# One more order for the four engines of a two-pass transformer block, with FP4 weight rounding placed earlier

### What is the reference?

```python
x = x + tanh(g_xattn[0]) * softplus_attention(ctx, ctx, layernorm(x), rel_bias)   # 16 heads, causal, divided by the row sum
x = x + tanh(g_ffn[0])   * moe(layernorm(x), gate_w, expert_w)                    # top 2 of 8 experts, 128x128 each
x = x + tanh(g_xattn[1]) * x_block(layernorm(x), ctx, ctx)
x = x + tanh(g_ffn[1])   * fp4_ffn(layernorm(x))

def x_block(Q, K, V):                       # one head
    X = layer_norm(Q + softmax(Q @ K.T / sqrt(128)) @ V)
    return layer_norm(relu(X @ W1 + b1) @ W2 + b2 + X)

def fp4_quant_dequant(a):                   # blocks of 16 along the row
    scale = max(abs(block)) / 6.0
    return grid[searchsorted(mid, abs(a / scale))] * sign(a) * scale

def fp4_linear(a, w):
    return fp4_quant_dequant(a) @ fp4_quant_dequant(w).T

def fp4_ffn(x):                             # 128 -> 352 -> 128
    return fp4_linear(silu(fp4_linear(x, w_gate)) * fp4_linear(x, w_up), w_down)
```

### Which lines change?

- `AHEAD_A` goes from 7 to 8 and `LAST2` falls by one: the first stages of the second pass (statistics A, `q2T`, its scores, `sm`) are done one tile further ahead of the rest, and the feed-forward stages (`v`, its FP4 rounding, `xqT`, the `up` and `down` matmuls) move one step forward. The rounds become 21 in place of 20. `AHEAD`, `AHEAD_B` and `AHEAD_C` stay.
- `WEIGHTS` goes from -2 to -4, and `ffn_w` is loaded ahead of the expert weights.
- On each engine the stages of a step have another order. GpSimd in the second pass: `x2b`, round, `vq`, `zg`, `x3`, `hq`, `lnD` (before: `vq`, `lnD`, `x2b`, round, `hq`, `zg`, `x3`). VectorE finishes the FP4 rounding of `h` in the step in which it begins, with that of `v` between. ScalarE does `xh` first in a step, then `q2`, `out_s`, `xxT`, `pr`, `hid`, `v`, `xqT`, `hm`, `q2s`, `prT`, `vm`, `hqT`, `th`, `q2T`, `zh` (before: `prT`, `zh`, `vm`, `xh`, `xxT`, `out_s`, `q2`, `q2T`, `hid`, `hqT`, `xqT`, `hm`, `v`, `pr`, `th`, `q2s`). TensorE in the second pass: `hqT`, gate, `q2T`, `up`, `down`, scores, `xhT`, `vatt`, `hid`, `xqT`, `z`, `prT`, `z`. In the first pass the two score matmuls, the expert matmuls and the logits trade places too. No instruction of a tile is added, removed or resized.

The diff, cut to the constants, the loads, the second pass on GpSimd, and the second pass on VectorE as it is after:

```diff
@@ -240,12 +240,12 @@
 
         FIRST1, LAST1 = -6, TILES - 1 + 1
         SETUP = -5
-        FIRST2, LAST2 = -8, TILES - 1 + 3
+        FIRST2, LAST2 = -9, TILES - 1 + 2
         AHEAD = 17
-        WEIGHTS = -2
+        WEIGHTS = -4
         CONSTS = 5 + E + 2
         QPARTS = ((0, 1), (1, 4), (4, TILES))
-        AHEAD_A, AHEAD_B, AHEAD_C = 7, 4, 3
+        AHEAD_A, AHEAD_B, AHEAD_C = 8, 4, 3
         ROUNDS = range(-max(AHEAD_A, AHEAD_B, AHEAD_C), TILES - min(AHEAD_A, AHEAD_B, AHEAD_C))
 
...
@@ -279,17 +279,16 @@
 
             sp.dma_start(kexp[:, 1, :, :].rearrange("p n c -> p (n c)"), keys[:, 1, :]).then_inc(keys_in[1], 16)
             load_values(0, 0)
-            sp.dma_start(weT[:, :, :], expertT).then_inc(sig["expert_in"], 16)
+            sp.dma_start(w4[:], ffn_w).then_inc(sig["w4_in"], 16)
             sp.dma_start(x_all[:, 4:TILES, :], x_rows[:, 4:TILES, :]).then_inc(sig["x_rest"], 16)
             load_values(1, 1)
+            sp.dma_start(weT[:, :, :], expertT).then_inc(sig["expert_in"], 16)
             for t in range(2, TILES):
                 p = t % 2
                 sp.wait_ge(keys_in[p], 8 * (t - p))
                 sp.dma_start(kexp[:, t, :, :].rearrange("p n c -> p (n c)"), keys[:, t, :]).then_inc(keys_in[p], 16)
                 sp.wait_ge(values_in[p], 8 * (t - p))
                 load_values(t, p)
-                if t == 2:
-                    sp.dma_start(w4[:], ffn_w).then_inc(sig["w4_in"], 16)
                 if t == 6:
                     sp.dma_start(kT_all[:, :, :], ctxT).then_inc(sig["kT_in"], 16)
                     sp.dma_start(ctx_all[:, :, :], ctx_rows).then_inc(sig["ctx_all_in"], 16)
...
@@ -411,33 +410,13 @@
                     pool.tensor_scalar(gain_h[:], tanh_g[:, 3:4], -1 / 12, None, ALU.mult).then_inc(sig["gains_ready"], 1)
...
-                yield 0.19
-                for t, p in tile(s + 1):
...
-                    unscaled(vq[:, p, :], vn[:, p, :], vs[:, p, 3, :], sig["v_xq"])
-                yield 0.46
-                for t, p in tile(s + 2):
...
-                    pool.tensor_tensor(lnD[:, p, 2:3], lnD[:, p, 1:2], neghalf[:, 0:1], ALU.pow).then_inc(sig["rstd3"], 1)
-                yield 0.66
+                yield 0.00
                 for t, p in tile(s + 3):
...
                     pool.tensor_tensor(x2b[:, p, :], x_all[:, t, :], tbeta[:], ALU.add).then_inc(sig["x2b_ready"], 1)
-                yield 0.67
+                yield 0.00
...
@@ -452,21 +431,43 @@
                     pool.tensor_tensor(norms[:, :, 2], norms[:, :, 1], neghalf[:, 0:3], ALU.pow).then_inc(sig["rstd2"], 1)
...
                     pool.tensor_tensor(norms[:, :, 3], norms[:, :, 0], norms[:, :, 2], ALU.mult).then_inc(sig["nmr2"], 1)
-                yield 0.67
+                yield 0.00
+                for t, p in tile(s + 2):
...
+                    pool.tensor_scalar(vs[:, p, 3, :], vs[:, p, 1, :], lnD[:, p, 2:3], None, ALU.mult).then_inc(sig["v_sm"], 1)
...
+                    unscaled(vq[:, p, :], vn[:, p, :], vs[:, p, 3, :], sig["v_xq"])
+                yield 0.51
+                for t, p in tile(s + 3):
...
+                    pool.tensor_tensor(zg[:, p, :], zh[:, p, :], tgamma[:], ALU.mult).then_inc(sig["zg_ready"], 1)
+                yield 0.79
+                for t, p in tile(s + 3):
...
+                    pool.tensor_tensor(x_all[:, t, :], zg[:, p, :], x2b[:, p, :], ALU.add).then_inc(sig["x3_ready"], 1)
+                yield 0.87
                 for t, p in tile(s):
...
                     unscaled(hq[:, p, 0:FF], hn[:, p, :], hs[:, p, 1, :], sig["h_xq"])
-                yield 0.96
-                for t, p in tile(s + 3):
...
-                    pool.tensor_tensor(zg[:, p, :], zh[:, p, :], tgamma[:], ALU.mult).then_inc(sig["zg_ready"], 1)
...
-                    pool.tensor_tensor(x_all[:, t, :], zg[:, p, :], x2b[:, p, :], ALU.add).then_inc(sig["x3_ready"], 1)
+                yield 1.00
+                for t, p in tile(s + 3):
...
+                    pool.tensor_scalar(lnD[:, p, 0:1], mvD[:, p, 0:1], -1.0, None, ALU.mult).then_inc(sig["nmr3"], 1)
...
+                    pool.tensor_tensor(lnD[:, p, 1:2], mvD[:, p, 1:2], eps[:, 0:1], ALU.add).then_inc(sig["ve3"], 1)
...
+                    pool.tensor_tensor(lnD[:, p, 2:3], lnD[:, p, 1:2], neghalf[:, 0:1], ALU.pow).then_inc(sig["rstd3"], 1)
...
-                if at(s, SETUP + 2):
-                    query_stats(2)
-                if at(s, SETUP + 3):
+                if at(s, SETUP + 5):
...
                     wq.scales()
                     wq.inverse()
                     wq.scaled()
+                if at(s, SETUP + 2):
+                    query_stats(2)
                 if at(s, WEIGHTS + 2):
                     wq.add()
                 if at(s, WEIGHTS + 3):
...
             def step2(s):
                 yield 0.00
+                for t, p in tile(s):
...
+                    dve.scalar_tensor_tensor(out=ha[:, p, :], in0=th[:, p, :], scalar=1.0, in1=Y[:, 0:FF], op0=ALU.add, op1=ALU.mult)\
...
+                yield 0.00
+                for t, p in tile(s + 9):
+                    row_stats(1, p, x_all[:, t, :], "x2_ready", t, "statsA")
+                yield 0.00
+                for t, p in tile(s):
...
+                    dve.tensor_tensor(hh_[:, p, :], ha[:, p, :], M0[:, 0:FF], ALU.mult).then_inc(sig["h_ready"], 1)
+                yield 0.00
+                for t, p in tile(s + 8):
+                    round_stats(1, t, p, "statsA", "mvA")
+                yield 0.00
+                for t, p in tile(s):
...
+                    fp4_h(t, p).largest()
+                yield 0.18
+                for t, p in tile(s + 5):
...
                     dve.tensor_tensor_reduce(out=sm[:, p, :], in0=T[:, P:2 * P], in1=same_batch[:], scale=-float(D) ** -0.5, scalar=-NEG,
...
+                yield 0.18
                 for t, p in tile(s + 2):
                     row_stats(0, p, x_all[:, t, :], "x3_ready", t, "statsD")
+                yield 0.18
                 for t, p in tile(s):
...
                     fp4_h(t, p).scales()
+                yield 0.26
                 for t, p in tile(s + 2):
...
                     dve.bn_aggr(mvD[:, p, :], st[1][:, p, 0, :]).then_inc(sig["mv3"], 1)
+                yield 0.37
                 for t, p in tile(s):
                     fp4_h(t, p).inverse()
+                yield 0.37
                 for t, p in tile(s + 4):
                     row_stats(2, p, S[:, 2, 384:512], "vatt_ready", t, "statsB")
+                yield 0.48
                 for t, p in tile(s):
                     fp4_h(t, p).scaled()
+                yield 0.48
                 for t, p in tile(s + 4):
...
                     dve.tensor_scalar(mvR[:, (t - AHEAD_B) % 2, 2, 3:4], soft[:, p, 1:2], -1e-6, soft[:, p, 1:2], ALU.mult, ALU.mult)\
...
                     round_stats(2, t, p, "statsB", "mvB")
+                yield 0.48
+                for t, p in tile(s + 2):
...
+                    fp4_v(t, p).largest()
+                yield 0.72
+                for t, p in tile(s + 3):
+                    row_stats(3, p, S[:, (1, 3)[p], 0:D], "z_ready", t, "statsC")
+                yield 0.72
+                for t, p in tile(s + 2):
...
+                    fp4_v(t, p).scales()
+                yield 0.72
                 for t, p in tile(s + 3):
                     round_stats(3, t, p, "statsC", "mvC")
+                yield 0.72
+                for t, p in tile(s + 2):
+                    fp4_v(t, p).inverse()
+                    fp4_v(t, p).scaled()
+                yield 0.72
+                for t, p in tile(s):
+                    fp4_h(t, p).add()
+                yield 0.74
+                for t, p in tile(s + 2):
+                    fp4_v(t, p).add()
+                yield 0.77
+                for t, p in tile(s):
+                    fp4_h(t, p).take_off()
+                yield 0.77
+                for t, p in tile(s + 2):
+                    fp4_v(t, p).take_off()
...
```

More of the change, by code:

```diff
@@ L516, in step1 @@
                     normed(xn[:, p, :], x_all[:, t, :], ln[0], p, 1, sig["xn_ready"])
-                yield 0.49
+                yield 0.76
+                for t, p in tile(s + 4):
+                    act.wait_ge(sig["y0_ready"], t + 1)
+                    act.wait_ge(sig["y1_ready"], t + 1)
+                    freed(act, sig["w_ready"], t, 2)
+                    act.activation(ex[:, p], y[:, p], ACT.Exp).then_inc(sig["exp_done"], 1)
+                yield 0.79
+                for t, p in tile(s + 1):
+                    act.wait_ge(sig["normT_ready"], t + 1)
+                    if from_(t, 2):
+                        act.wait_ge(sig["moe0_ready"], t - 1)
+                        act.wait_ge(sig["moe1_ready"], t - 1)
+                    act.activation(xT[:, p, :], S[:, 3, 0:P], ACT.Copy).then_inc(sig["xT_saved"], 1)
+                yield 0.79
                 for t, p in tile(s + 6):
@@ L532, in step1 @@
```

(109 more changed lines are left out.)

404 lines of the change are left out of this document (152 added, 252 removed).

### Where does the old version spend its time?

The page is one execution under the profiler, slowest core; times in us unless marked ns, Lnnn a source line. Parts: engine busy times, 40 slices in busy tenths (PEclk is TensorE's granted clock), DMA queues, the critical chain, the costliest instruction groups (busy, mean ns, idle before and its releaser), DMA issues.

```text
span 238.4 us, 4890 instructions
## 1 busy us (share of the span) xinstructions
PE 186.8 (78%) x1019; PEld 136.3 (57%) x1019; DVE 198.9 (83%) x810; ACT 173.0 (73%) x504; POOL 171.8 (72%) x416
## 2 busy tenths in 40 slices
PE   0684968789999999978676667888888888768563
PEld 0573756567776777656343354666666666555352
DVE  5388999999998999997556579999999999898870
ACT  4693588479998788766587878888887887765541
POOL 3205134487789777999979889999988999899511
PEclk9999799999999999999799979999999999997997
DMA  6998998700000000000000000000000000000000
GB/s 176 342 353 273 329 303 276 245 1 3 0 0 5 0 0 1 4 0 0 1 0 4 1 0 0 12 15 11 11 14 15 11 10 6 12 12 11 22 14 22
DMA packets 11148, 15.00 MB, mean 63 GB/s; under 512 B 1520, under 2 KB 6128, under 8 KB 10992
## 3 DMA queue, kind: packets, MB, share of 16 engines
q1 hardware_dynamic: 10688, 14.65, 19.0%
q10 hardware_dynamic: 432, 0.05, 0.1%
HBM read 13.65 MB, written 1.05 MB: 62 GB/s over the span
## 4 chain that ended last, share of the span: by engine, by line
DVE 25%; POOL 24%; PE 23%; issue 17%; ACT 8%; POOLq 1%; DMA 1%; DVEq 0%; ACTq 0%
PE Y L674 5%; POOL lnR L452 5%; PE S L666 4%; DVE y L942 3%; PE M L731 2%; PE S L800 2%; DVE x_all L937 2%; PE M L686 2%; POOL lnR L450 2%; ACT xxT L591 2%; POOL top L375 2%; DVE w L1062 2%; PE S L830 2%; POOL psum L390 1%; PE S L785 1%
## 5 line engine op out<-in xcount | busy, mean ns | idle before, releaser
L674 PE MATMUL Y<-vblk,w 128*128 128x72 f32 x256 | 34.7, 280 | 3.3 <-DVE w L1062 3.0
L666 PE MATMUL S<-qexp,kexp 128*128 128x128 f32 (+1 forms) x128 | 31.3, 373 | 5.7 <-ACT qexp L503 3.8
L674 PEld LDWEIGHTS Y<-vblk,w 128*128 128x128 f32 x256 | 31.1, 193 | 5.8 <-DVE w L1062 5.7
L666 PEld LDWEIGHTS S<-qexp,kexp 128*128 128x128 f32 x128 | 25.7, 217 | 14.9 <-issue 8.6
L942 DVE SCALAR_TENSOR_TENSOR y<-S,kneg,rab 128x256 f32<-128x256 f32 x64 | 23.6, 410 | 4.7 <-PE S L666 4.2
L937 DVE SCALAR_TENSOR_TENSOR x_all<-M,wf,x_all 128x128 f32<-128x128 f32 x64 | 21.8, 340 | 4.1 <-POOL wf L385 3.6
L545 ACT ACTIVATE ex<-y 128x768 f32<-128x768 f32 x16 | 13.5, 843 | 10.8 <-DVE y L942 5.5
L452 POOL TENSOR_TENSOR lnR<-lnR,neghalf 128x3 f32<-128x3 f32 x20 | 17.3, 866 | 1.6
L686 PE MATMUL M<-weT,xT 128*128 128x512 f32 x32 | 16.7, 603 | 2.2 <-DVE x_all L937 2.1
L531 ACT ACTIVATE part<-M,wf 128x128 f32<-128x128 f32 x64 | 18.2, 367 | 0.3
L503 ACT ACTIVATE qexp<-S 32x128 f32<-32x128 f32 x64 | 17.0, 266 | 1.2 <-PE S L703 0.6
(11 more groups left out here) (167 smaller groups left out, 634.4 us busy)
## 6 DMA issues: line engine op xcount, KB each, us to landing
vblk<-in_values SPq DMA_DIRECT2D x16, 288.0 KB, 4.1
kexp<-in_keys SPq DMA_DIRECT2D x16, 256.0 KB, 4.0
kT_all<-in_ctxT SPq DMA_DIRECT2D x1, 1024.0 KB, 8.7
out_x<-out_s SPq DMA_DIRECT2D x16, 64.0 KB, 1.5
x_all<-in_x SPq DMA_DIRECT2D x1, 768.0 KB, 8.2
w<-in_ffn_w SPq DMA_DIRECT2D x1, 576.0 KB, 7.1
weT<-in_expertT SPq DMA_DIRECT2D x1, 512.0 KB, 6.0
x_all<-in_x SPq DMA_DIRECT2D x1, 192.0 KB, 3.9
```

What stands on the lines that cost most here:

```text
L666: mm = pe.matmul(S[:, b, c0:c0 + G * n], kexp[:, t, 2 * b + half, :], qexp[:, p, :, SEQ * b + q0:SEQ * b + q0 + n], start=True, stop=True)
L674: mm = pe.matmul(Y[:, c], w[:, p, half, g, :], vblk[:, t, half, g, :], start=(half == 0), stop=(half == 1), skip_group_check=True)
```

### How fast was the old version?

| | before |
|---|---|
| median of 3 runs | 240.04 us |
| profiled execution / its span | 240.22 us / 238.4 us |
| mean granted TensorE clock | 0.966 |
| busy PE / PEld | 186.8 us (78%) / 136.3 us (57%) |
| busy DVE | 198.9 us (83%) |
| busy ACT | 173.0 us (73%) |
| busy POOL | 171.8 us (72%) |
| DMA | 15.00 MB, nearly all of it in the first fifth of the span |

### What was expected?

GpSimd was taken to bound the second pass, VectorE and TensorE the first. 240.0 + 0.5 - 0.7 - 0.5 - 1.0 = 238.3 us; predicted 238.5 us, between 234.5 and 242.5.

### What happened to the run time?

Change in run time: +0.49%.

The changed kernel took 241.97 us (median of 20 runs, 240.64 to 243.29), the kernel before 240.5 us in the 20 runs beside it. The ratio is 1.0049 (95% interval 1.0029 to 1.0068), so the change made the kernel about 1.2 us slower. The profiled execution took 242.11 us, its span is 240.1 us, its mean granted clock 0.952.

A forecast was written before the change was run, and what follows sets the result against it.

The forecast's parts named there:

- the tail: From the last round to the last output copy, 19.7 us before: last `v` comes earlier, -1.0 us.
- The steady step: Second pass in its steady state: bound by GpSimd, stays at about 6.1 us a step, so 0.
- My way to the other side: Second pass: VectorE's statistics wait behind `v`; the loop grows to 6.4 us, twelve steps cost 3.6 us, time 242 us.
- one more round: GpSimd's work ahead of the last round: a round added in a step with some slack, about +0.5 us.
- the early weights: At the start: rounding the weights two steps sooner fills VectorE's holes, -0.7 us.
- the first pass: First pass, some 75 us: VectorE idle 2.6 us, of which 0.5 was counted as gain.

The follow-up runs named there:

- filling: 13 extra identity transposes on TensorE in the last steps: in the kernel before 240.81 us, ratio 0.999; in the changed kernel 240.12 us, ratio 0.9938.

### Why was the prediction wrong, and what the runs showed?

The forecast was 238.3 us as a sum (238.5 as the likeliest case, 234.5 to 242.5), a small gain. The kernel took 241.97 us, inside that range but on the other side: it became 0.49% slower than the kernel before (interval 0.29% to 0.68%).

**The failed step was the tail.** I had priced the stretch from the last round to the last output copy at -1.0 us, because the last `v` comes earlier in it; it became 2.2 us longer (21.9 in place of 19.7). I had put any change of TensorE's clock there at nothing, without a reason. The part from the last round to the last `hq`, where the gain was to come from, did not change (17.20 us against 17.14). The part behind it, the output projection of the last tile, which I had not looked at, went from 2.57 to 4.73 us. What I should have read from the orders: ScalarE's copy of `hqT` now stands behind `hm` of the next tile, which waits for VectorE, so TensorE has no work for 2.2 us. With that copy alone put back ahead of `hm` the kernel took 241.45 us (ratio 1.0008, 0.9965 to 1.0052) and the stretch from the last round to the last copy shrank from 21.9 to 21.2 us, but the clock fell all the same. With the late copy alone put into the kernel before, the clock fell too and the last `hq` was followed by 3.89 us in place of 2.57, but the time (ratio 1.0018, 0.9976 to 1.0061) is not clear of noise. So the late copy is not the only thing that lets the clock fall in the new order, and which other part of it does stays open. The old order has little to spare: in its only profile without filling the clock fell as well, but at 235.7 us, 0.3 us before the last matmuls ended.

**The steady step: the number was right, the reason was not.** I had said that the second pass is bound by GpSimd's own back-to-back work at 6.1 us a step and that the change would leave it so. The step stayed at 6.1 us. But GpSimd had 34.09 us of work in 40 in place of 36.43 and a new wait of 0.28 us a step for `mvD`, so its own work was no longer what set the step. With one VectorE instruction of 128x22 moved behind another, no work added, the step went to 6.29 us, and the kernel was 0.9% and 1.4% slower than the kernel before in two comparisons. A lighter GpSimd and a new wait came out at the same 6.1 us; that they cancelled is luck. My way to the other side, that this loop grows to 6.4 us, gave 242 us, nearly the measured time, but by chance: it did not happen in the changed kernel.

**Ahead of the last round: the sum was near, its terms were not.** I had +0.5 us for one more round, -0.7 for the early weights and -0.5 for the first pass, together -0.7; the last round started 0.45 us earlier, in one pair of traces. It varies more than that: 214.40 to 216.52 us in four traces whose order is the changed one up to there, 215.31 to 216.56 in three of the old one (means 0.5 us apart). With the early loading and rounding of the weights undone the last round started 2.9 us later and the kernel took 244.83 us, 3.2 us more than the changed kernel beside it, so in this order they are worth four times what I gave them. The term was mis-sized: I had taken it from VectorE's idle time in the old order, and why it is worth more I did not test. The rest of the new order cost 2.5 us, where I had 0 (+0.5 and -0.5). Of these, 2.0 us are there when VectorE begins the first tile's 128x512 work, at 15.74 us in place of 13.70, so most of it lies at the start and not in the steps; how much is uncertain, as that point stood at 15.71 and 14.35 us in two traces of the changed kernel. What causes it is not tested. One thing that differs in the first pass is that ScalarE's `qexp` is idle 9.3 us in all for the query transposes, which stand later in TensorE's step now, against 0.6 us before.

### What carries over to other kernels?

Price the end of a pipeline apart from its steps, and look there at the granted clock as well as at the durations: where it falls ahead of the last matmuls, that can cost more than a new order saved in all steps before, and some matmuls that nobody needs, put into TensorE's idle time, can win it back. When an order changes, look on every engine for an instruction that now stands behind one that waits for a later tile. And an unchanged step time is no proof that what bound it before still does.

### What I had not expected of the hardware

A VectorE `tensor_scalar` of 128x22 took 0.53 us in 13 of its 16 executions in the changed kernel, against 0.15 us before. It starts 0.29 us into GpSimd's `hq` and ends with it (219.51 + 0.53 = 220.04, 219.22 + 0.79 = 220.01 us). The Trainium skill, "SBUF — State Buffer", section "Who interferes with whom", says of the port pair that GpSimd shares with VectorE's two-port modes, which a `tensor_scalar` can enter: "Whoever issues first gets the shared pair for the whole instruction; the other **fully blocks** (not throttle)." The end times agree. GpSimd is held too: with that instruction moved, GpSimd's `pow` of 128x1 took 0.93 us in place of 0.57 when VectorE's 128x352 operation began 0.01 us ahead of it.

The granted clock also dips for some 3 us in the middle of the second pass, at 140 to 143 and 215 to 218 us in the kernel before, after TensorE had been busy for 5.81 of 10 us (130 to 140) and 3.31 of 5 us (210 to 215). Such a dip lay on the last tiles in the changed kernel (220 to 223 us), and the way from the last round to the last `hq` was hardly longer: 17.20 us with it, 17.12 us in the changed kernel with the 13 useless transposes, which had no dip there. In the kernel before with the late copy the dip lasted some 7 us (0.53 from 219 to 226 us), and that way took 18.2 us in place of 17.14.
